# Eight-core macaron block: three transfer rates in the planner, tokens loaded first, unread turns of the identity on TensorE at both ends, and a new planned order

**Profiler page.** The page is one execution under the profiler, slowest core; times in us unless marked ns, Lnnn a source line. Parts: engine busy times, 40 slices in busy tenths (PEclk is TensorE's granted clock), DMA queues, the critical chain, the costliest instruction groups (busy, mean ns, idle before and its releaser), DMA issues.

```text
span 543.1 us, 12011 instructions; the slowest of 8 cores (533.4 to 543.1 us)
## 1 busy us (share of the span) xinstructions
PE 462.9 (85%) x4812; PEld 250.1 (46%) x4812; DVE 386.2 (71%) x696; ACT 375.7 (69%) x570; POOL 156.7 (29%) x407
## 2 busy tenths in 40 slices
PE   3577888999899997998778988998899998998676
PEld 2454444765565643452122222444344555764455
DVE  3246887788787689983299999987978675497033
ACT  2237676967968983859917896688699877866621
POOL 4556343135136043204000100042223355014010
PEclk9667899999999999799987999999999997798959
DMA  8465784000301306201300000000611302200000
GB/s 110 99 123 139 165 140 65 2 4 27 92 4 41 79 3 118 40 2 48 71 2 2 2 2 4 2 3 5 144 31 40 53 4 55 36 2 12 3 1 10
DMA packets 41055, 24.21 MB, mean 45 GB/s; under 512 B 6200, under 2 KB 39208, under 8 KB 41000
## 3 DMA queue, kind: packets, MB, share of 16 engines
q1 hardware_dynamic: 41000, 23.45, 22.0%
HBM read 14.11 MB, written 8.91 MB: 42 GB/s over the span
## 4 chain that ended last, share of the span: by engine, by line
PE 53%; DVE 17%; ACT 16%; issue 5%; DMA 4%; POOL 3%; SPq 1%; POOLq 0%; DVEq 0%; ACTq 0%
PE PS L1020 16%; DVE NM L1286 14%; ACT EXPS L1155 10%; PE PS L1121 8%; PE PS L998 7%; PE PS L970 7%; PE PS L1131 4%; PE PS L945 4%; DMA QS<-CTS 2%; DMA X<-x 2%; PE PS L1043 1%; PE PS L1063 1%; PE PS L1090 1%; PE PS L986 1%; PE PS L1051 1%
## 5 line engine op out<-in xcount | busy, mean ns | idle before, releaser
L1286 DVE TENSOR_REDUCE NM<-PS 128x2 f32<-128x1024 f32 (+1 forms) x248 | 283.6, 1181 | 68.6 <-PE PS L970 39.9
L1155 ACT ACTIVATE EXPS<-PS 128x1024 f32<-128x1024 f32 (+1 forms) x280 | 237.6, 901 | 57.0 <-PE PS L998 55.5
L1020 PE MATMUL PS<-EXPS,V 128*32 128x256 f32 (+2 forms) x1984 | 133.2, 386 | 2.4 <-POOL EXPS L1540 1.5
L998 PE MATMUL PS<-QS,KS 64*128 64x256 bf16 (+2 forms) x992 | 103.5, 283 | 24.9 <-ACT EXPS L1155 12.2
L970 PE MATMUL PS<-KS,QS 64*128 64x512 bf16 (+3 forms) x544 | 99.0, 381 | 13.2 <-DVE NM L1286 10.2
L998 PEld LDWEIGHTS PS<-QS,KS 64*128 64x128 bf16 x992 | 34.8, 96 | 93.6 <-ACT EXPS L1155 41.3
L1020 PEld LDWEIGHTS PS<-EXPS,V 128*32 128x32 f32 x1984 | 52.4, 112 | 41.3 <-issue 21.1
L1556 POOL CAST CT<-NM 128x8 bf16<-128x8 f32 (+2 forms) x44 | 8.5, 193 | 200.7 <-DVE NM L1300 112.2
L1121 PE MATMUL PS<-HID,W 128*128 128x256 f32 x228 | 58.8, 411 | 0.4 <-DVE HID L1465 0.3
L970 PEld LDWEIGHTS PS<-KS,QS 64*128 64x128 bf16 x544 | 26.3, 96 | 57.7 <-DVE NM L1286 30.4
L1121 PEld LDWEIGHTS PS<-HID,W 128*128 128x128 f32 x228 | 45.0, 205 | 9.8 <-issue 2.3
(11 more groups left out here) (125 smaller groups left out, 465.1 us busy)
## 6 DMA issues: line engine op xcount, KB each, us to landing
KS<-scratch_parts SPq DMA_DIRECT2D x20, 192.0 KB, 4.1
scratch_parts<-PARTS SPq DMA_DIRECT2D x19, 192.0 KB, 2.4
QS<-scratch_parts SPq DMA_DIRECT2D x18, 192.0 KB, 4.8
scratch_parts<-PARTS SPq DMA_DIRECT2D x20, 128.0 KB, 2.3
QS<-query_rows SPq DMA_DIRECT2D x6, 256.0 KB, 7.4
scratch_parts<-PARTS SPq DMA_DIRECT2D x21, 64.0 KB, 2.1
KS<-key_rows SPq DMA_DIRECT2D x4, 256.0 KB, 7.7
QS<-CTS SPq DMA_DIRECT2D x48, 6.0 KB
```

What stands on the lines that cost most here:

```text
L998: last = pe.matmul(ring_bank(s, BANK, e)[:, i * n * P:(i + 1) * n * P], KS[at, par, 2 * g + q, kt * P:(kt + 1) * P], QS[at, par, 2 * g + q ...
L1020: last = pe.matmul(to[32 * j:32 * j + 32, (lo - a0) * P:na * P], V[:, l % 2, kt, VW * h:VW * h + 32], exps(l, u, g, kt)[:, j, :], start=(k ...
L1155: act.activation(planes, both_banks(of, many * w).rearrange("p e (q n) -> p e q n", q=many), ACT.Exp)\
L1286: dve.tensor_reduce(least, both_banks(of, many * n).rearrange("p e (q n) -> p e q n", q=many), AXX, ALU.max, negate=True).then_inc(sm["v_r ...
```

**Old kernel.**

| | us |
|---|---|
| median of 3 runs | 544.58 (544.16 to 547.04) |
| the profiled execution, its own time | 544.77 |
| its span, slowest core (core 0) | 543.1 |
| spans of all cores | 533.4 to 543.1 |

**Computes.**

```python
x = x + 0.5 * ffn(layernorm(x))     # layer 0
x = x + attn(layernorm(x))          # layer 1
x = x + 0.5 * ffn(layernorm(x))     # layer 2
```

```python
x  = x + (softmax(mask(q @ k.T * HD**-0.5)) @ v) @ wo.T      # q, k = per-head rms norms
y  = rms(x) * n2_w
o0 = gelu(y @ up0.T) @ down0.T                               # 256 hidden features
o1 = silu(y @ w1.T) * (y @ w2.T) @ down1.T
o2 = gelu(gelu(gelu(y @ l1.T) @ l2.T) @ l3.T) @ l4.T
o3 = gelu(gelu(y @ down3.T) @ up3.T) @ out3.T
x  = x + sum(weight[e] * o[e] for e in range(4))
```

**Modification.** Three things in the planner, one in the program.

- Transfers are planned at three rates in place of one: 165 KB per us for weights, 115 for tokens, the tables of rows and the stacks, 230 for stores.
- `FIRST` has `vectors` ahead of `x0`, and its priorities now lie so far apart that `URGENCY` can't change their order. Before, it did: the order was vectors, x0, heads, w_early, x1, keys00, x3, keys01, rows01, shares, x2, rows00. Now it is as written.
- `is_filled` and `fills`: before PE's steps of layer 0's preparation, of the last output and of the last expert chunk, where the planner sees PE idle for over 0.4 us ahead of the step, `keep_busy` issues turns of the identity into the step's own bank, ahead of its wait for input. Their number is 0.8 of the planned idle time by 0.115 us, and 18 for the very first. The step overwrites what they wrote. The planner counts these stretches as filled for its model of the clock.
- `URGENCY`, `RELUCTANCE`, `CUT_RELUCTANCE` and `EVEN` have new values, all of them. What is computed stays the same, every number in every step; table loads of ACT fall from 39 to 33.

```diff
-FIRST = ["x0", "vectors", "w_early", "x1", "heads", "x2", "x3"] + [f"{k}0{e}" for k in ("keys", "rows") for e in range(2)] + ["shares"]
+FIRST = ["vectors", "x0", "w_early", "x1", "heads", "x2", "x3"] + [f"{k}0{e}" for k in ("keys", "rows") for e in range(2)] + ["shares"]
...
-URGENCY = {('diag', 0): 4495.4, ('diag', 2): 733.9, ('draw',): -795.2, ('evac', 0): -2184.8, ('evac', 1): -1786.2,
+URGENCY = {('diag', 0): -374, ('diag', 2): 244.8, ('draw',): -460.9, ('evac', 0): 1088.9, ('evac', 1): -263.3,
...
-RELUCTANCE = 904.94
+RELUCTANCE = 846.33
...
-CUT_RELUCTANCE = 462.31
-
-EVEN = 821.27
+CUT_RELUCTANCE = 605.89
+
+EVEN = 645.31
...
-KB_US = 165.0
+KB_US, ROWS_KB_US, STORES_KB_US = 165.0, 115.0, 230.0
...
-            return PREP[0][int(what[1:])][1] * P * D * 4 / 1024 / KB_US
-        return NEXTRA * H // 2 * S * 2 / 1024 / KB_US if what[:4] in ("keys", "rows") else 0.1
+            return PREP[0][int(what[1:])][1] * P * D * 4 / 1024 / ROWS_KB_US
+        return NEXTRA * H // 2 * S * 2 / 1024 / ROWS_KB_US if what[:4] in ("keys", "rows") else 0.1
...
+IDLE = {}
+TURN_US, FILLED, FILL_LEAST, FIRST_FILL, FILL_FROM = 0.115, 0.8, 0.4, 18, 4.4
+
+
+def is_filled(s):
+
+    last = (LAYERS - 1, len(DONE[LAYERS - 1]) - 1)
+    return s[0][0] == "p" and s[1] == 0 or s[0][0] == "m" and s[1:3] == last or s[:3] == ("out", last[0], len(UNITS[last[0]]) - 1)
+
+
+def fills(s):
+
+    if s == ("p_turn", 0, 0):
+        return FIRST_FILL
+    return int(FILLED * IDLE[s] / TURN_US) if is_filled(s) and IDLE[s] > FILL_LEAST else 0
...
-        way["d", ("load", name)] = 1e6 - 1e3 * n
+        way["d", ("load", name)] = 2e6 - 1e5 * n
...
+                IDLE[op[1]] = now - free_at[e]
+                if is_filled(op[1]) and IDLE[op[1]] > FILL_LEAST:
+                    stream(max(free_at[e], FILL_FROM), now)
...
                 def ring_slot(s):
 
                     take_banks(s)
+                    keep_busy(s)
                     return ring_bank(s)
+
+                def keep_busy(s):
+                    for _ in range(fills(s)):
+                        pe_waits.wait_ge("g_draw", sm, 1)
+                        pe.transpose(ring_bank(s)[:, 0:P], ident[:, :], ident[:, :])
```

More of the change, by code:

```diff
@@ L378, in transfer_us @@
         if what[0] == "x":
-            return PREP[0][int(what[1:])][1] * P * D * 4 / 1024 / KB_US
-        return NEXTRA * H // 2 * S * 2 / 1024 / KB_US if what[:4] in ("keys", "rows") else 0.1
+            return PREP[0][int(what[1:])][1] * P * D * 4 / 1024 / ROWS_KB_US
+        return NEXTRA * H // 2 * S * 2 / 1024 / ROWS_KB_US if what[:4] in ("keys", "rows") else 0.1
     if kind in ("p_store", "stack"):
         n = made(*name[1:4])[1] * P * P * 2 / 1024
-        return n * (SLOTS if kind == "stack" else STORES[name[3]][name[4]][1]) / KB_US
-    return {"turn": 0.1, "rows2": 2 * NEXTRA * H // 2 * S * 2 / 1024 / KB_US, "m_x": 0.5}[kind]
+        return n * (SLOTS if kind == "stack" else STORES[name[3]][name[4]][1]) / (ROWS_KB_US if kind == "stack" else STORES_KB_US)
+    return {"turn": 0.1, "rows2": 2 * NEXTRA * H // 2 * S * 2 / 1024 / ROWS_KB_US, "m_x": 0.5}[kind]
 def table_of(op):
```

24 lines of the change are left out of this document (added).

**Estimate beforehand.** PE was taken to bound most of the middle, with chains of dependent steps at both ends; -5.0 - 2.0 - 2.0 = -9.0 against 544.77, with 0.5 taken back, gave 536.3 us, range 529 to 544.

**After the run.** The kernel now needs 1.5% less time.

The changed kernel takes 535.89 us (median of five runs, four of them from 533.9 to 536.33), against 544.58 before: a ratio of 0.985 (0.981 to 0.988). In some executions of any of these kernels the cores of one die show a lower granted clock and take some per cent longer, and those are left out of every ratio, range and mean here. Run once more beside the experiments it gave 535.29 against 545.38, 0.982 (0.979 to 0.985). The prediction was 536.3.

What follows compares the result with a forecast made beforehand.

Steps and rivals of the forecast that it cites:

- Start, -5.0: Layer 0's preparation: earlier tokens, POOL's new order and a faster clock save 5.0 us, bounds -1.8 and -8.
- a rival for all cores: Unread turns don't raise the clock, each costs 0.21 us at the low level: 550.3 us, chance 0.04.
- Within it, the clock: At the start, the high clock saves 1.3 us a chunk on the chain and about 0.9 on the first `p_qk`.
- Turns cost 0 where covered: Start and end: unread turns, 0.13 us each at the high clock, fit PE's waits and were costed at 0.
- Turns count for the clock: On PE, unread turns count as work that brings the high clock, against what the Trainium skill says.
- Middle, -2: Middle of the kernel: -6 + 3.5 + 2.9 - 2.7, about -2 us; bounds +7.4 more and -4 more.
- the nine `max`: Nine `max` moved ahead of layer 0's last AO: 10.9 us of DVE, hidden, and 3.5 of PE, not hidden: +3.5.
- UM's place: Layer 0's last expert chunk: two `max` instead of eight between the last AO and the add, -6 us.
- +2.9 and -2.7: Layer 1: scores and values ahead of the fourth chunk's turn cost 2.9 us; a shorter way to the next unit's first `max` saves 2.7.
- End, -2.0: Last expert chunk: 38 expert matmul instructions in 9.4 us instead of 11.45, in all -2.0; bounds -3 and +3.
- DVE is crowded: Rival for the middle: DVE can't hide nine more `max`, all on the path, 543.7 us, no change; chance 0.12.
- More than that: Faster rival: the low-clock stretch from 453.5 us goes as well, some 5.5 us less, 530.8 us; chance 0.21.

Runs made afterwards that it cites:

- old order with both: The kernel before in its own order, with the changed kernel's order of first loads and its 164 unread turns: ratio 0.983, then 537.22 us (0.986).
- experiments 1 and 2: Changed kernel without any unread turn: 540.25 us; without only the end's 50: 536.65; with two unread bf16 matmuls in place of each turn: 534.85.

**Why the prediction was right, and which of its terms were not.**

The mechanism of the two ends was right: the clock came by unread turns. That of the middle was wrong in its main term, and that the time of 536.3 lies 0.4 from 535.89 is in part luck. The terms, against the table (old order with both, for what isn't order; mean of cores; one profile each):

- *Start, -5.0.* Measured -3.8 at the last AO turn of layer 0 (210.2 to 206.4), though the first `max` came 5.2 earlier; 1.4 was given back on the way. On core 0 the marks came as forecast: spreads at 15.6 (forecast), 15.45 (measured), 7.7 apart (8.0 and 7.9; 10.2 less 1.3 and 1.1 is 7.8), first `max` 31.7 and 31.88. But that core kept its clock; the mean first `max` was 32.9, as four cores lost it at 14 and then paid for turns at the low pitch, which the forecast had only as a rival for all cores.
- *Within it, the clock.* Mis-sized. I gave it 1.5 ahead of the first spread and 1.3 a chunk. On the new order it gave 0.5 or less ahead of the first spread (16.1 without turns, 15.6 to 16.3 with), and 0.9 a chunk behind; POOL's order gave 1.3 a chunk for my 1.1, the loads 2.2 at the first spread (19.2 to 17.0) for my 1.8. Turns of the start are worth 2.1 in all.
- *Turns cost 0 where covered.* Right at the high level: the spread follows the thirteen by 0.1 us, and `m_down` waits 0.17 behind the nine. Beyond the cover they cost what they take, at 0.11 to 0.12 each, not 0.13.
- *Turns count for the clock.* Right, by experiments 1 and 2. The Trainium skill ("TensorE: Matmul & The Clock Gate", Part 4: PE-mode transpose), by which the high level doesn't engage for transposes, is not borne out here: on core 1 PE has nothing but unread turns from 4.23 to 7.7 us, and the granted clock goes to 1.00 at 7.1 (its eighteen turns take 3.58 us, those of core 0, which gets the high level at 8.6, take 4.10).
- *Middle, -2.* This is where a step failed: that PE is the bound from 90 to 204 us and DVE can hide the nine `max`, so that they cost their 3.5 of PE. The same stretch on core 0 of the changed kernel:

```profile
90.00:204.00 114.00, 102.83 (x1170) 63.09 (x1168) 97.78 (x193) 83.38 (x122) 40.38 (x95) 1.00 0.14 30
```

PE now idles 11.2 of 114 us, where it idled 5.1; DVE is busy 6.5 more. PE's `score` matmuls wait 3.5 us there for ACT's exponentials, and its `max` matmuls 3.2 us for DVE's reduces (0.7 before). The new order cost 5.6 up to the last AO turn (206.4 to 212.0). Of that 2.4 is there at the first `max`, which stands behind the third spread (1.7 of PE work done ahead, by the forecast), and 3.2 comes behind it. Not all is the nine: PE's list has seven of them ahead of that turn, and also three scores, one values step and two turns of layer 1, which I had not counted; no run separates them. Against the kernel before, the last AO turn came 1.8 later (210.2 to 212.0), which was one of my signs of being wrong. UM's place gave -6.9 (9.0 behind AO, then 2.1), not -6. From U to M, where I had +2.9 and -2.7, it took 0.8 more (42.5, then 43.3). Together -0.3 at M, where I had -2.3. That the whole new order, its part at the start included, is still worth about 2 (-1.1 by the runs, -1.4 and -3.6 by two pairs of profiles) came by terms that I didn't have: between M and A (73.6, then 72.1), and behind A, where the falls near 450 went.
- *End, -2.0.* Measured -2.3 from the last YN to the end (21.8 to 19.5). The 38 took 8.9, where I had 9.4.
- *Table loads at 0 and 0.5 for whole expert blocks* were not tried apart.
- Rivals. "DVE is crowded" was half real, at 5.6 in place of 3.5, and was made up by UM. "More than that": the stretch from 453 did go, and no core of nine profiles has a long one there, so by the new order and not by chance, and on core 0, which set the time before, it took some 5 us along (I had 5.5); in the mean of the cores that is 1.2 (nine of forty, 5.3 each). The forecast was made against core 0's execution, and came out because the terms that it lacked and those that it had too large are of one size.

**What to carry to other kernels.**

- Where a tensor engine waits, ask what its clock does behind the wait. Three reduces put ahead of one add made it 5.2 us late, and the whole 7.6, as the clock fell in the idle time. Here it paid to fill idle time with work that nobody reads as long as it fits, and forty turns too many cost nothing that shows in the end.
- A low clock matters only where the engine is the bound. Read the stretch's busy rows first: 20 us at 0.50 beside a full DVE cost nothing. And an engine that is 96% busy need not be the bound for what is added: with more reduces ahead of the same point, PE idled twice as long in that stretch.
- For a program on eight cores, compare the mean of the spans as well as the slowest: an edit that removes a stroke of bad luck from one core in four is worth more in the time than in the mean.

**What the runs showed that I had not expected.**

- The same program keeps or loses the high level at 14 us from core to core (four cores of eight in the changed kernel's first profile, two in its second), and in the first profile the first `max` of those four comes 1.1 to 4.1 us later than on the others. What decides it stays open.
- Unread fp32 turns of the identity raise the clock (1.00 from 7.1 to 8.9 us on), as two bf16 matmuls of 128 columns each in their place do (6.9 to 9.3), and the two can't be told apart in the time.
- Loads and turns together (-7.9) are worth more than the two alone add up to (-5.7): with the late x2 the wait behind the turns was 2.43 us on core 0, and five cores of eight lost the clock early, against one of sixteen.
